# Products without use added to TensorE's waits in a Perceiver layer

## The diff under test

A helper issues a product of two tiles that are at hand, several times, into a PSUM bank that is overwritten or not read afterwards. It is called at eight places; between two passes, among the norms, behind the self attention and in the routing.

```diff
+def keep_warm(pe, out, left, right, times):
+    for _ in range(times):
+        pe.matmul(out, left, right, start=True, stop=True)

 project_context, TensorE's last instructions:
                 for piece in pieces(i):
                     project(*piece)
+            pe.wait_ge(s_size, STEPS)
+            keep_warm(pe, dif[:, 0:CH], c.wv_hi[:, 0, 0:P], c.wv_hi[:, 0, :], 8)

 attend_context, TensorE's first instructions:
+            keep_warm(pe, den[:, 0:P], c.ident[:, :], c.ident[:, :], 16)
             pe.wait_ge(s_shift, 4)
             turn(pe, sc[0])
+            keep_warm(pe, den[:, 0:P], c.ident[:, :], c.ident[:, :], 4)
             pe.wait_ge(s_ones, CHUNKS)

 attend_context, its last:
             for t in range(NT):
                 residual(t, [G - 1]).then_inc(s_mm, 1)
+            keep_warm(pe, den[:, 0:P], c.ident[:, :], c.ident[:, :], 7)
             for t in range(NT):
                 pe.wait_ge(s_h, t + 1)
                 for k in range(DC):
                     mm = pe.transpose(...)
                 mm.then_inc(s_tp, 1)
+                if t < 2:
+                    keep_warm(pe, den[:, 0:P], c.ident[:, :], c.ident[:, :], 5)

 self_attend, its last:
             shares(G - 1)
+            keep_warm(pe, full[0][:, :], c.swvT[:, 0, 0:P], c.swvT[:, 0, :], 4)

 mix_and_route:
             logits(NT - 1)
+            keep_warm(pe, yp[1][:, :], c.swoT[:, 0, 0:P], c.swoT[:, 0, :], 3)
             pe.wait_ge(s_set, 8)
             pe.wait_ge(s_mask, 1)
...
             mm.then_inc(s_turned, 1)
+            keep_warm(pe, yp[1][:, :], c.swoT[:, 0, 0:P], c.swoT[:, 0, :], 2)
```

## The computation

```python
x = x + xattn(layernorm(x), ctx)      # 16 heads of 32; softmax over 8192 keys
x = x + attn(layernorm(x))            # per-head layernorm of Q and K, softmax over 512 keys,
                                      # z = context . mean(sparse_W_V); the 128 largest of 512 z are kept,
                                      # y = z_sparse x mean(sparse_W_O), then W_O
x = x + ffn(layernorm(x))             # 8 experts 512 -> 1024 -> 512, the top 2 of a softmax gate
```

## Baseline

| what | before |
|---|---|
| median of 3 runs | 1615.36 us (1612.66 to 1617.96) |
| profiled execution, its own time | 1609.56 us |
| its span in the trace | 1607.8 us |
| TensorE busy (matmul) | 1506.4 us, 94% of the span |
| VectorE busy | 1257.0 us, 78% |
| ScalarE busy | 1040.8 us, 65% |
| GpSimd busy | 409.7 us, 25% |
| mean granted clock of TensorE | 0.971 of full speed |
| chain that ended last | PE 14% of the span, others about 0% |

### Its profile

One profiled execution on the slowest core, in us unless ns is written; L12 is line 12 of the kernel. 1 busy time (PEld: TensorE's weight loads), 2 busy tenths in 40 slices (PEclk: granted clock), 3 DMA queues, 4 the chain that ended last, 5 costly groups with the idle time before them and its releaser, 6 DMA issues. The chain is left out here.

```text
span 1607.8 us, 23321 instructions
## 1 busy us (share of the span) xinstructions
PE 1506.4 (94%) x8494; PEld 846.6 (53%) x8494; DVE 1257.0 (78%) x1883; ACT 1040.8 (65%) x1342; POOL 409.7 (25%) x225
## 2 busy tenths in 40 slices
PE   6799999999999979999999999999998864899998
PEld 4466666666666533333333333333345631699996
DVE  5677776776777879999999999999875668477664
ACT  3366666666666778888888888888537841244441
POOL 5445545636555012304000300100005320100002
PEclk9899999999999989999999999999989986799999
DMA  4454444544544455455545454545146036299994
GB/s 183 157 190 152 165 176 136 179 164 151 195 146 144 131 151 132 117 146 161 153 112 151 111 126 114 123 113 130 31 67 134 2 121 253 100 324 351 361 343 137
DMA packets 119776, 254.55 MB, mean 158 GB/s; under 512 B 10152, under 2 KB 26536, under 8 KB 115184
## 3 DMA queue, kind: packets, MB, share of 16 engines
q1 hardware_dynamic: 117632, 248.35, 49.7%
q0 software_dynamic: 1408, 4.46, 0.9%
q10 hardware_dynamic: 624, 0.27, 0.1%
HBM read 182.26 MB, written 61.34 MB: 152 GB/s over the span
## 5 line engine op out<-in xcount | busy, mean ns | idle before, releaser
L748 ACT ACTIVATE att_pr<-att_sc 128x1024 f32<-128x1024 f32 x512 | 496.5, 1022 | 74.1 <-PE att_sc L665 74.1
L798 DVE TENSOR_TENSOR att_tot<-att_tot,att_pr 128x2048 f32<-128x2048 f32 x200 | 467.2, 2336 | 21.1 <-ACT att_pr L748 0.9
L491 DVE CUSTOM_DVE_ANT_0 ctx_size<-ctx_tot,ctx_size 128x512 f32<-128x512 f32 x512 | 333.1, 688 | 131.2 <-PE ctx_tot L411 127.8
L462 ACT ACTIVATE ctx_size<-ctx_dif 128x1024 f32<-128x1024 f32 x256 | 262.7, 1026 | 124.3 <-PE ctx_dif L411 124.3
L665 PE MATMUL att_sc<-g_stacks,att_kst 98*128 98x512 f32 x1024 | 308.9, 424 | 1.5 <-DVE g_stacks L589 1.5
L665 PEld LDWEIGHTS att_sc<-g_stacks,att_kst 98*128 98x128 f32 x1024 | 173.6, 189 | 236.0 <-ACT att_pr L748 210.6
L679 PE MATMUL att_o<-att_pr,att_val 128*32 128x512 f32 x2048 | 272.7, 604 | 2.0 <-issue 1.9
L411 PE MATMUL ctx_dif<-ctx_k_dif,f_q_hi 32*128 32x512 f32 x512 | 129.5, 500 | 9.3 <-DVE ctx_best L491 5.3
L411 PE MATMUL ctx_tot<-ctx_k_sum,f_q_hi 32*128 32x512 f32 x512 | 129.0, 499 | 0.0
L86 PE MATMUL f_proj<-f_wv_hi,g_stacks 128*128 128x512 f32 x320 | 119.8, 417 | 0.0
L86 PE MATMUL f_proj<-g_stacks,f_wk_hi 128*128 128x512 f32 x352 | 119.3, 420 | 0.3 <-DVE f_k_lo L206 0.3
(11 more groups left out here) (282 smaller groups left out, 2113.7 us busy)
## 6 DMA issues: line engine op xcount, KB each, us to landing
m_w<-in_W SPq DMA_DIRECT2D x30, 2048.0 KB, 10.7
att_kst<-keys_scratch SPq DMA_DIRECT2D x192, 256.0 KB, 3.9
f_raw<-in_ctx SPq DMA_DIRECT2D x32, 1024.0 KB, 6.0
keys_scratch<-f_k_hi SPq DMA_DIRECT2D x32, 512.0 KB, 2.8
keys_scratch<-f_k_lo SPq DMA_DIRECT2D x32, 512.0 KB, 3.2
values_scratch<-ctx_v SPq DMA_DIRECT2D x32, 512.0 KB, 3.3
att_val<-values_scratch SPq DMA_DIRECT2D x64, 256.0 KB, 2.7
rows_scratch<-mix_blank SPq DMA_DIRECT2D x1, 3840.0 KB, 23.8
```

The lines of the kernel that those rows point to most:

```text
L462: act.activation(size[:, i % ABS, :], dif[:, :], ACT.Abs).then_inc(s_size, 1)
L491: dve.tensor_tensor_reduce(out=size[:, i % ABS, r * CH:(r + 1) * CH], in0=tot[i % 2][:, r * CH:(r + 1) * CH], in1=size[:, i % ABS, r * CH: ...
L748: act.activation(pr[:, T % SLOTS, 2 * s:2 * s + 2, :], sc[(2 * T + s) % PAIRS][:, :].rearrange("p (j q) -> p j q", j=2), ACT.Exp, scale=SC ...
L798: dve.tensor_tensor(tot[b % 2][:, :, :], so_far, pr[:, T % SLOTS, :, :], ALU.add).then_inc(s_add, 1)
```

## A guess before measuring

From the end of the routing on, the chain of waits was taken as TensorE nearly alone, restarting at half pace. The terms summed to about 9 us, taken as 8 because some places miss full clock: 1607 us, between 1602 and 1614.

## Measured

New time over old: 0.9961, so close to no change.

The changed kernel takes 1608.42 us (median of 5 runs, 1605.68 to 1611.05), against 1615.36 us before (5 runs, 1609.81 to 1617.96): a ratio of 0.9961 with a 95% interval of 0.9943 to 0.9979, so 0.2 to 0.6% faster. The profiled execution took 1605.97 us.

The account below looks back on a forecast made before the run.

Parts of the forecast that it names:

- Norms and self projections: Among the norms: about 2 us of slow clock in the first 24 passes, another 0.6 us from the transposes before.
- After the self attention: Ahead of VectorE's long search: the first products pay about 0.9 us of their 3.68 us for the slow clock.
- Boundary between the two passes over the context: The turn may fall from 1.11 to about 0.7 us; sixteen products before it fill the wait, leaving 0.3 us.
- Routing: In the routing: about 0.9 us from rank products, 1.9 from biases, 2.4 from row products, starting the expert stage earlier.
- did reach the end: From routing to expert stage: all gains start the expert stage earlier, and there TensorE sets the end.
- The strongest way to slower: Extra products at half pace delay boundary's turn 3 us, routing's mask and stage end 4 us: 1622 us; slower 0.05.

## Afterwards

### Why the prediction was right, and where its sum was not

The main cause of the 6.9 us is TensorE's clock at its restarts: it stood at 0.50 (1.2 GHz) after waits of a few microseconds before, and at 1.00 (2.4 GHz) with the added products. It is shown by a run with the same 100 matmul instructions at the same places, cut to 32 weight columns and 2 moving columns: 1613.6 us, 0.9996 of before (0.9979 to 1.0013), the clock at 0.50 again in the products after the waits. The Trainium skill says on the page "TensorE: Matmul & The Clock Gate", under "What's actually happening", that "the default state is throttled, and activity releases the throttle"; this pair of runs agrees, 0.50 with nearly empty instructions and 1.00 with full ones.

The forecast was 1607 us, of 1602 to 1614; 1608.42 came out. Step by step, by stretches between the same two events in the traces before and after:

- *Norms and self projections, 2 us from the first projections and 0.6 us from the transposes before them.* Right: the stretch from the norm's first statistics to the first transposes of the self projections went from 23.93 to 21.12 us, 2.8 us less. The first 24 passes went from 12.70 to 10.54 us, and the projections began 0.65 us earlier.
- *After the self attention, 0.9 us ahead of the search.* Right: 0.88 us.
- *Boundary between the two passes over the context, 0.3 us: the turn, four transposing products, gets shorter, and the sixteen products before it need as long as the wait.* The size was too small (0.97 us), and the gain came from elsewhere. The sixteen ran at full clock (3.81 us) and did not delay the turn: it began 7.97 us after the last score product of the first pass in both traces. It took 0.66 instead of 1.11 us, but that gave nothing, as the score products behind it then waited for the keys' transfer and began 2.82 us after its start, against 2.66 us before. What gained was the score products themselves, at a clock of 1.00 against 0.50: from their start to the second tile's it was 4.40 instead of 5.53 us. The sum had left that out, so that this term came out positive by luck.
- *Routing, 0.9 us from the rank products (they count each row's place with its expert), 1.9 us from the products with the experts' biases, 2.4 us from the row products that pick the first expert tile's rows: 5.2 us.* This is the term that was mis-sized: the stretch from the last kept z (the end of VectorE's search) to the first expert product only went from 35.99 to 35.00 us, 1.0 us less. Rank products and biases did as said (1.1 us up to the step that waits for the rank, and 1.8 us). The row products gave 0.7 us: the clock fell to 0.50 within 1 us of their start, although TensorE did not pause. And the three products ahead of the mask cost 1.8 us: the clock had fallen in the logits, so they took 5.34 us, where 2.7 us (three at 0.9 us) had been assumed, and the rank products began 1.94 us after the mask instead of 0.15 us. The logits themselves lost 0.8 us to that fall. What the routing gained did reach the end, as forecast: from the first expert product on, it is 213.11 us before and 213.18 after.
- *The strongest way to slower: the added products run at half pace and hold up what waits.* It did come true in the routing, in part, and at no other place of the changed kernel's trace. It cost 1.8 us there; the biases and the norms alone paid more.

That 1608.42 us lies 1.4 us from the forecast is luck in part: the routing gave 1.0 us in the trace where 5.2 had been summed up, the other places 4.7 us where 3.8 had been, and the medians moved 2 us more than the stretches.

The step that failed is thus the assumption that TensorE arrives at the routing's wait with the full clock and so keeps it. The gate's logits ahead of the wait move 8 columns an instruction, and in the changed kernel the clock was already at 0.50 in their last 1.5 us with TensorE busy all the time. Two runs bear out that the hold-up comes from products at half clock, though no trace has all three at full clock: at 0.9 us each they would have ended before the mask was there. With one product ahead of the mask the rank products were not held, but ran at half clock (1.85 us), and the two products behind them, now 3.62 us long, held up the block's end by 1.7 us: the stretch was 35.28 us. With the routing's products alone, in a trace where the logits kept the full clock and it fell in the first added product, the hold was 1.0 us and the stretch 33.36 us. So the routing's gain, with the same code there, was 1.0 us in one trace and 2.6 us in the other; without any of the five the stretch was 36.22 us and the kernel took 1610.61 us.

The 4.9 us that the stretches give already hold a loss of 0.8 us at the start of the self attention (83.62 to 84.40 us), where the clock stood at 0.50 for longer than before. The kernels with one product ahead of the mask and with none in the routing, whose code is the same up to there, had 83.70 and 83.56 us, so the 0.8 us are this trace's own and not the change's. That the medians give 6.9 us and the stretches 4.9 lies within the measured interval of 3.4 to 9.2 us, since the first pass ends 6 us apart between executions with the same instructions up to there.

What stays open: whether narrow products (8 moving columns in the logits, 8 rows in the biases) are what lets the clock fall while TensorE is busy. The traces place the falls in or behind them, but no kernel with wider work there was tried. Narrow products are not enough by themselves: the same logits kept 1.00 in the kernel before (1.91 us), and a second set of 8-row biases (1.98 us) is followed, before and after, by 64 passes at full clock (7.41 us).

### What to carry to other kernels

Where TensorE restarts at half clock after a wait of a few microseconds and other engines or a block's end hang on its first products, work without use in the wait can give the time back; look at the granted clock of the restart and add up only those places where TensorE's first products are on the path. Price the added products at half clock, too: one that is longer than the rest of the wait at that pace moves the wait instead of removing it. Changes of a few microseconds are read from stretches between events of one trace, since spans and single times move by more.

### What the hardware showed that was not expected

- The clock fell while TensorE was busy without a pause: to 0.50 for the last 1.5 us of the 8-column logits in one trace, at their end or in the first wide product behind them in two others, and within 1.5 us after the 8-row biases in all three traces that reached them at 1.00 (row products 5.47, 5.47 and 5.46 us, where 32 passes at the pace of the expert products, 7.41 us for 64, would take 3.7 us).
- The same program varies ahead of any change: the last score product of the first pass came between 564.07 and 570.40 us in six traces. What sets it stays open.
